# Layer norm of an edge-attention stage moved from VectorE to ScalarE, one split moved to GpSimd

### What does this kernel compute?

```python
# x: (16, 512, 128); 256 edges src -> dst, 4 heads of 32
x = _layernorm(x + diffusion(x, adj, ...))        # 8 Euler steps
x = _layernorm(x + dilated_lstm(x, adj, ...))     # skips 1 to 4

def edge_attention(H):                            # third layer
    Xq, Xv = H @ W_lin.T, H @ W_val.T             # by heads
    e = einsum('behd,hd->beh', leaky_relu(Xq[:, src] + Xq[:, dst], 0.2), a)
    e = e + log(adj[src, dst] + 1e-8)
    attn = segment_softmax(e, src)
    Y = segment_sum(attn[..., None] * Xv[:, dst], src)   # back onto the 512 nodes
    return Y @ W_out.T
x = _layernorm(x + edge_attention(x))             # (s - mean) / sqrt(var + 1e-5)
x = _layernorm(x + masked_self_attention(x, adj, ...))
```

### What was edited?

The norm is applied as `sum * rstd + shift` by ScalarE, with `shift = -mean * rstd` from a new small VectorE instruction. The low part of the weighted values is made by GpSimd between two of its old steps. The lags of all steps stay.

```diff
+    def dve_shift(self, dve, g, n):
+        k = n % self.slots
+        wait(dve, self.rooted, g, n)
+        dve.scalar_tensor_tensor(self.shift[:, k, :], self.mean_var[:, k, :, 0], -1.0, self.rstd[:, k, :],
+                                 ALU.mult, ALU.mult).then_inc(self.shifted.sem, 1)
+
+    def act_apply(self, act, g, n, out):
+        k = n % self.slots
+        wait(act, self.shifted, g, n)
+        for c in range(C):
+            last = act.activation(out(c), self.sum[:, k, c, :], ACT.Identity, bias=self.shift[:, k, c:c + 1],
+                                  scale=self.rstd[:, k, c:c + 1])
+        last.then_inc(self.normed.sem, 1)
...
             def _(pool):
-                staggered(pool, ((0, weighted), (3, lambda g, n: norm.pool_root(pool, g, n))))
+                def av_low(g, n):
+                    wait_apart(pool, av_hi, g, n)
+                    pool.tensor_tensor(av_s[:, n % 2, 1], av[:, n % 2], f(av_s[:, n % 2, 0]),
+                                       ALU.subtract).then_inc(av_lo.sem, 1)
+                staggered(pool, ((0, weighted), (1, av_low), (3, lambda g, n: norm.pool_root(pool, g, n))))
...
             def _(act):
-                staggered(act, ((1, av_high), (2, y_high)))
+                def apply(g, n):
+                    norm.act_apply(act, g, n, lambda c: rows(g, n)[:, :, c].rearrange("p a d -> p (a d)"))
+                staggered(act, ((1, av_high), (2, y_high), (4, apply)))
...
             def _(dve):
-                def av_low(g, n):
-                    wait(dve, av_hi, g, n)
-                    dve.tensor_tensor(av_s[:, n % 2, 1], av[:, n % 2], f(av_s[:, n % 2, 0]),
-                                      ALU.subtract).then_inc(av_lo.sem, 1)
...
-                def apply(g, n):
-                    norm.dve_apply(dve, g, n, lambda c: rows(g, n)[:, :, c].rearrange("p a d -> p (a d)"))
-                staggered(dve, ((1, av_low), (2, y_low), (3, statistics), (4, apply)))
+                staggered(dve, ((2, y_low), (3, statistics), (4, lambda g, n: norm.dve_shift(dve, g, n))))
```

More of the change, by code:

```diff
@@ L111, in __init__ @@
         self.rstd = sb("rstd", [P, slots, C])
+        self.shift = sb("shift", [P, slots, C])
         self.power = sb("power", [P, C])
@@ L115, in __init__ @@
         self.eps_added, self.rooted, self.normed = c("eps_added"), c("rooted"), c("normed")
+        self.shifted = c("shifted")
     def dve_stats(self, dve, g, n):
@@ L149, in dve_apply, with start_dve, start_act @@
         last.then_inc(self.normed.sem, 1)
-    def start_dve(self, dve):
-        credit(dve, self.summed, self.counted, self.averaged, self.normed)
+    def dve_shift(self, dve, g, n):
[10 more added lines that the diff above has]
+        last.then_inc(self.normed.sem, 1)
+    def start_dve(self, dve, apply=True):
+        credit(dve, self.summed, self.counted, self.averaged, self.normed if apply else self.shifted)
+    def start_act(self, act):
+        credit(act, self.normed)
     def start_pool(self, pool):
@@ L1394, in _ @@
             def _(pool):
-                credit(pool, av_done)
+                credit(pool, av_done, av_lo)
                 norm.start_pool(pool)
@@ L1410, in _ @@
                 credit(act, av_hi, y_hi)
+                norm.start_act(act)
                 def av_high(g, n):
@@ L1420, in y_high @@
                     act.copy(y_s[:, n % 2, 0], ps[:, n % 2]).then_inc(y_hi.sem, 1)
-                staggered(act, ((1, av_high), (2, y_high)))
+                def apply(g, n):
+                    norm.act_apply(act, g, n, lambda c: rows(g, n)[:, :, c].rearrange("p a d -> p (a d)"))
+                staggered(act, ((1, av_high), (2, y_high), (4, apply)))
             @block.vector
             def _(dve):
-                credit(dve, av_lo, y_lo)
-                norm.start_dve(dve)
-                def av_low(g, n):
-                    wait(dve, av_hi, g, n)
-                    dve.tensor_tensor(av_s[:, n % 2, 1], av[:, n % 2], f(av_s[:, n % 2, 0]),
-                                      ALU.subtract).then_inc(av_lo.sem, 1)
+                credit(dve, y_lo)
+                norm.start_dve(dve, apply=False)
                 def y_low(g, n):
```

### Where does the old version spend its time?

How to read it: one execution, slowest core, us unless ns; L and a number is a source line. 1 busy time by engine, 2 the same in 40 slices (tenths; PEclk the granted TensorE clock), 3 DMA queues, 4 the chain that set the end, 5 groups by cost and what they waited for, 6 DMA issues and landing times. The chain is left out here.

```text
span 1639.4 us, 25733 instructions
## 1 busy us (share of the span) xinstructions
PE 1477.5 (90%) x8096; PEld 1257.9 (77%) x8096; DVE 896.3 (55%) x2586; ACT 576.9 (35%) x1079; POOL 282.2 (17%) x333
## 2 busy tenths in 40 slices
PE   5899999995999899989999919674999999999997
PEld 4688988884768767957966818573799999999997
DVE  6623343434545655665574573594556556556553
ACT  2211202111444354344444404321444444444443
POOL 0054334213100200020010033152011111121001
PEclk9999999997899999999999959875899999999998
DMA  6010000002000000000000020001322222222210
GB/s 165 0 33 20 13 13 26 0 0 83 1 1 1 1 0 0 0 0 0 0 0 1 1 98 1 1 0 39 78 58 66 58 64 61 64 54 66 61 43 14
DMA packets 39354, 48.45 MB, mean 30 GB/s; under 512 B 5495, under 2 KB 23421, under 8 KB 39037
## 3 DMA queue, kind: packets, MB, share of 16 engines
q1 hardware_dynamic: 39292, 47.69, 11.6%
HBM read 18.31 MB, written 4.19 MB: 14 GB/s over the span
## 5 line engine op out<-in xcount | busy, mean ns | idle before, releaser
L1816 PEld LDWEIGHTS t_banks<-t_v,t_prob 128*128 128x128 f32 x2048 | 269.5, 192 | 22.0
L1702 DVE CUSTOM_DVE_ANT_0 t_masked<-t_banks,t_mask 128x512 f32<-128x512 f32 x256 | 176.2, 690 | 136.0 <-PE t_banks L1786 136.0
L1816 PE MATMUL t_banks<-t_v,t_prob 128*128 128x33 f32 x2048 | 250.5, 267 | 0.0
L1641 ACT ACTIVATE t_prob<-t_banks 128x512 f32<-128x512 f32 x256 | 153.1, 598 | 187.1 <-PE t_banks L1805 186.9
L880 ACT ACTIVATE d_gates<-d_banks,d_gate_bias 128x256 f32<-128x256 f32 (+2 forms) x312 | 163.1, 567 | 109.7 <-PE d_banks L98 106.1
L96 PE MATMUL d_banks<-d_h_split,d_wih_split 128*128 128x256 f32 (+2 forms) x312 | 149.5, 479 | 14.4 <-DVE d_h_split L720 10.6
L98 PE MATMUL d_banks<-d_h_split,d_wih_split 128*128 128x256 f32 (+2 forms) x312 | 148.9, 477 | 0.0
L97 PE MATMUL d_banks<-d_h_split,d_wih_split 128*128 128x256 f32 (+2 forms) x312 | 148.8, 477 | 0.0
L1803 PE MATMUL t_banks<-t_stack 98*128 98x512 f32 x256 | 117.3, 458 | 0.4 <-ACT t_stack L1668 0.4
L134 POOL TENSOR_SCALAR ln_var_eps<-ln_mean_var 128x4 f32<-128x4 f32 x48 | 13.0, 271 | 587.2 <-DVE ln_mean_var L126 587.2
L1786 PE MATMUL t_banks<-t_stack 96*128 96x512 f32 x256 | 103.3, 406 | 0.0
(11 more groups left out here) (347 smaller groups left out, 3302.9 us busy)
## 6 DMA issues: line engine op xcount, KB each, us to landing
t_stack<-t_qk SPq DMA_DIRECT2D x192, 128.0 KB, 2.4
x_all<-in_x SPq DMA_DIRECT2D x16, 256.0 KB, 5.4
xt<-in_xT SPq DMA_DIRECT2D x16, 256.0 KB, 2.6
out<-x_all SPq DMA_DIRECT2D x16, 256.0 KB, 2.3
s_adjt<-in_adjT SPq DMA_DIRECT2D x1, 1024.0 KB, 5.5
s_adj<-in_adj SPq DMA_DIRECT2D x1, 1024.0 KB, 7.8
d_at<-in_adjT SPq DMA_DIRECT2D x1, 1024.0 KB, 5.3
d_wih<-in_WihT SPq DMA_DIRECT2D x1, 1024.0 KB, 5.1
```

The source lines that it names most:

```text
L1641: act.activation(prob[:, m % 4, c], ps[:, T + t % 2], ACT.Exp, scale=-1.0).then_inc(exp_done.sem, 1)
L1702: dve.tensor_tensor_reduce(masked[:, t % 2], ps[:, S + t % 2], mask[:, c], 1.0, -BIG, ALU.add, ALU.min, low[:, m % 4, c:c + 1]).then_inc(m ...
L1816: last = pe.matmul(ps[:, O + m % 2, q * (DH + 1):(q + 1) * (DH + 1)], prob[:, m % 4, c, q * P:(q + 1) * P], v_w[:, j, c, h], start=c == 0, ...
```

### How long did it take before?

| | |
|---|---|
| median time of the kernel | 1640.51 us (1640.17 to 1640.64) |
| span of the profiled execution | 1639.4 us |
| busy share of the span | PE 90%, DVE 55%, ACT 35%, POOL 17% |
| the stage that is changed | about 1048 to 1119 us of the span |
| its stretch 1080 to 1096 us, busy | PE 11.99, DVE 15.25, ACT 3.68, POOL 7.92 of 16 us |
| granted TensorE clock there | 0.82 of full speed |

### What was predicted before the run?

A VectorE-ScalarE ring was to bind: 2.63 + shift 0.15 + activations 1.2 + copies 0.31 and 0.58 + hand-offs 0.1, making 5.0 us a slot; +12 us over 13 slots, -2 at the end, gave 1650.5 us, range 1645.5 to 1657.

### Faster or slower?

Run time went up by 0.99%.

The changed kernel took 1657.0 us (median of 4 runs, 1653.3 to 1661.0) against 1640.6 us before: 1.0099 times as long, 95% interval 1.0078 to 1.0121. Run again beside the experiments, on one chip, it took 1659.7 us (1659.3 to 1660.0) against 1641.0 us, 1.0115 times (1.0098 to 1.0132). The first four runs form two groups, 1653.3 and 1653.5, and 1660.6 and 1661.0 us; the profiled execution is in the upper one, and no trace of the lower one exists.

A forecast was written before the change was run, and what follows sets the result against it.

The forecast's parts named there:

- a closed ring between VectorE and ScalarE: In each slot: y split, statistics, shift, normalization, two copies, next y split; forecast at 5.0 us, slower given chance 0.90.
- VectorE's work off the path: VectorE loses normalization (1.12 us) and low-part split (0.4 us), needing about 2.8 us a slot, yet the stage grows.
- four activations at 1.2 us together: ScalarE's normalization as four 128x128 activations, about 0.4 us each, overlapping to 1.2 us in the ring.
- the 13 slots that the prediction counted: Slots of the stage where the ring was to bind: 13 x (5.0 - 4.05) = +12 us.
- the ends of the stage give 2 us back: The last slots of the stage lose VectorE work, counted as -2 us.
- The chain through GpSimd: A chain through GpSimd in the stage, about 4 us a slot, that may pass the ring at half TensorE clock.
- TensorE at half clock: TensorE at half clock needs about 4.6 us a period of the stage and stays below the ring.

### Why was the prediction right, and where it missed?

The forecast was slower, 1650.5 us in a range of 1645.5 to 1657, by a closed ring between VectorE and ScalarE of 5.0 us a slot. The kernel became slower by that ring, of 5.37 us. That the median fell on the edge of the range is in part luck: 1657.0 us is the middle of two pairs of runs, at 1653.4 and at 1660.8 us, and the same kernel run again took 1659.7 us, outside the range. The likeliest value was 6.5 to 9 us too low.

**The main cause.** The order of the steps closes a ring of 5.37 us. The normalization on ScalarE waits for a shift that VectorE makes after the statistics of its slot; ScalarE's copies of the next slot stand behind the normalization, and VectorE's next y split behind the copy. From the trace after: y split 0.61 us, sum and statistics 2.03, shift with hand-off 0.27, normalization 1.55, first copy 0.30, second copy with hand-off 0.60, together 5.36; y's split started every 5.37 us where it had been 4.0. VectorE stood still 2.6 us in each slot. With the normalization alone moved and the low part left on VectorE the kernel took 1661.4 us, as much as with the whole change (1659.7 us on the same chip); with only the shift put ahead of the statistics in that kernel it took 1649.1 us (on another chip, where the kernel before took 1641.4 us). So the order of two steps, and not the amount of work, made 12 of the 20 us of that kernel. The other 8 us go with a shorter ring, of shift, statistics and GpSimd's root, which takes 4.46 us a slot where it was 4.0 before.

**VectorE's work off the path.** The prediction said that VectorE would need only 2.8 us of a slot and that this would not shorten the stage. Both held: in stretches of 16 us it was busy 7.65 us when the changed kernel was run again, which is 2.6 us a slot, against 15.25 before.

**The step that missed: four activations at 1.2 us together.** The normalization on ScalarE was sized from a 0.30 us cast and put at 0.4 us each, overlapping. They measured 0.48 us each, started 0.39 us apart, and held up the copy behind them for 1.55 us. The ring came to 5.37 instead of 5.0 us: over the 13 slots that the prediction counted, 13 x 0.35 = 4.6 us. The Trainium skill, "ScalarE: Activation LUTs", section "What ACT_TABLE_LOAD costs", gives 186 ns plus 0.833 ns per column with fixed scale and bias, about 93 ns more for each per-partition operand, and about 93 ns of overlap between neighbours; worked out for 128 columns and two such operands, an estimate of 479 ns. The trace agrees, with 479 ns as the median.

**A second step that missed: the ends of the stage give 2 us back.** They cost time instead. From the last y split to the next stage's first ScalarE instruction it took 9.66 us before and 10.83 us after, 1.2 us more: in the last slots two normalizations of 1.65 us stand at the very end, and a sum waited 1.8 us for one. At the start of the steady part two slots also took 5.62 and 6.58 us; in the second of these the sum waited 1.12 us for TensorE, which had waited 2.96 us for GpSimd's low part. With the low part left on VectorE the two slots took 5.36 us each, in the one run of it that was traced. In the profiled run the first to the last y split grew from 57.6 to 75.6 us, the end by 1.2 and the start by 0.7: that is the 19.9 us that the stage grew by.

**The chain through GpSimd.** The prediction put it at about 4 us a slot and said that it may pass the ring at half clock. It did not pass it, but at 4.9 us it lies right beneath. With GpSimd's low part alone the kernel took 1653.1 us at 4.9 us a slot, and with the shift put early in the changed kernel also 1653.1 us, at 4.9 us: opening the first ring brought only 6.6 us because this one took over. Its loop is root, weighting, low part, 16 matmuls, statistics, 9.86 us in two slots at half clock. With the root one slot later, so that the low part no longer stands behind a wait for fresh statistics, the kernel with GpSimd's low part alone took 1635.9 us, 5 us less than before the change. The losses of the two parts do not add up, 20 and 12 us apart and 19 together, since only the longest ring counts.

**TensorE at half clock.** The prediction gave it about 4.6 us a slot, below the ring. It did stay below, and the 4.6 us was a little too high: with the normalization alone moved and the shift early, the slots took 4.46 us over 16 us at a granted clock of 0.50.

**What stays open.** Two of the first four runs were 7 us faster than the other two, 1653.3 and 1653.5 us. The four runs on another occasion all lay at 1659.3 to 1660.0 us. The ring's period did not depend on the granted clock where a trace exists, and the faster runs left none; where they save the 7 us is not shown. One trace gives a hint. With the normalization alone moved, the profiled run took 1656.7 us and its three others 1661.3 to 1661.9 us. Beside the profiled run of the changed kernel it stands even at 700 us, is 2.5 us ahead when the stage begins, and gains another 1.4 us up to the last y split, as it has no slots of 5.62 and 6.58 us. Its period of 5.37 us is the same. So most of such a difference can arise outside the ring, but this is another kernel.

### What carries over to other kernels?

When work moves from a busy engine to an idle one, follow the program order of both engines around one slot and add up every closed path, each divided by the slots that it spans; the longest sets the period, whatever the busy shares say. A small result that another engine waits for belongs ahead of the long work of its slot, and a wait for something fresh belongs behind what others need; here such moves of one line were worth 7, 12 and 17 us. After the longest ring is opened the next one counts, so look for it before the first experiment.

### What did the runs show of the hardware?

The shift, 128x4 elements, took 0.13 us when GpSimd was idle and 0.57 us when it started beside a GpSimd instruction that reads SBUF. It then ended with that instruction: in the rows of the early shift, 1096.76 + 0.57 = 1097.33, and GpSimd's weighting 1096.70 + 0.62 = 1097.32. The Trainium skill, "SBUF — State Buffer", section "Who interferes with whom", says that a VectorE instruction with two SBUF inputs contends with a GpSimd instruction that reads SBUF, by an exclusive lock. The trace agrees, with these two ends 0.01 us apart.

The granted TensorE clock went between its two levels inside a steady stage. In the kernel before it was 1.00 (2.4 GHz) over 1085 to 1090 us, with TensorE busy for 2.49 of 5 us, and 0.50 (1.2 GHz) over 1095 to 1100 us, with TensorE busy for 5.00; y's split started 4.00 and 4.02 us after the last. With the low part alone on GpSimd and the root late, at 3.67 us a slot, it was 1.00 over 16 us with TensorE busy for 11.75 us. With the normalization alone on ScalarE and the shift early, at 4.46 us a slot, it was 0.50 over 16 us with TensorE busy for all 16.00. No run here shows what sets the level.
